# Causal attention: three banks of the maxima join the score ring in the tail, and each block's maxima are turned by one product

## What was changed

Each block's maxima parts lie in 32 columns for every one of the four row tiles (12 used, 20 kept at zero by a memset), so that one product turns all four tiles at once into 128 partitions. The copy to `mrow` is then 128x128 in place of 12x512, and the four stores go by row tile and no longer by head, with pieces of 128 elements in place of 512. Behind the last M item, from step 302 on (`wide`), the score ring has six banks: the three of `pS` and three of `pM`; what is left of the context products uses the fourth bank of `pM`. From there on the value products run in twos, every second step, up to the last two steps.

```diff
+WIDE = NSC + BANKS - 1
...
+        final = order.index(("M", CH * NG - 1))
+        self.wide = self.last_unit_step + 4
+        self.wide_clear = []
         for n, item in enumerate(order):
...
-            self.bank[item], self.clear[item], self.count[item] = n % BANKS, last[n % BANKS], counts[by]
-            last[n % BANKS] = (by, counts[by])
+            bank = n % BANKS if n <= final else BANKS - 1
+            self.bank[item], self.clear[item], self.count[item] = bank, last[bank], counts[by]
+            last[bank] = (by, counts[by])
+            if n == final:
+                self.wide_clear = last[:BANKS - 1]
...
-        mpart = sb("mpart", [P, TB, GRP, 3], BF16, ctx)
-        mrow = sb("mrow", [GRP * 3, L], BF16, ctx)
+        mpart = sb("mpart", [P, CH, 4, 32], BF16, ctx)
+        mrow = sb("mrow", [P, CH, P], BF16, ctx)
...
+        def scores_at(p):
+            past = p - GRP * plan.wide
+            if past < 0 or past % WIDE < NSC:
+                return pS[:, p % NSC if past < 0 else (GRP * plan.wide + past % WIDE) % NSC, :]
+            return pM[:, past % WIDE - NSC, :]
...
-                    for h in range(GRP):
-                        sp.dma_start(QT[ROWS:ROWS + 3, par, h, cols], mrow[3 * h:3 * h + 3, cols]).then_inc(mrow_in[k % 2], 16)
+                    for j in range(4):
+                        cols = slice(512 * (k % CH) + P * j, 512 * (k % CH) + P * j + P)
+                        sp.dma_start(QT[ROWS:ROWS + 3, par, :, cols],
+                                     mrow[32 * j:32 * j + 3 * GRP, k % CH, :]).then_inc(mrow_in[k % 2], 16)
...
+                nc.gpsimd.memset(mpart[:, :, :, :], 0.0).then_inc(s.mpad, 1)
...
+                    part = [mpart[:, k % CH, :, GRP * a:GRP * a + GRP] for a in range(3)]
...
-                        for j in range(4):
-                            src = mpart[:, 4 * (k % CH) + j, :, :].rearrange("p h a -> p (h a)")
-                            last = nc.tensor.transpose(pMb[bank][0:3 * GRP, j * P:(j + 1) * P], src, identb[:, :])
-                        last.then_inc(s.m_mm, 1)
+                        nc.tensor.transpose(pMb[bank][:, 0:P], mpart[:, k % CH, :, :].rearrange("p t n -> p (t n)"),
+                                            identb[:, :]).then_inc(s.m_mm, 1)
...
+                def score_bank(p):
+                    past = p - GRP * plan.wide
+                    if past < 0:
+                        if p >= NSC:
+                            pe.wait_ge(s.head_exp, p - NSC + 1)
+                        return scores_at(p)
+                    if past < NSC:
+                        pe.wait_ge(s.head_exp, p - NSC + 1)
+                    elif past < WIDE:
+                        name, count = plan.wide_clear[past - NSC]
+                        pe.wait_ge(s[name], count)
+                    else:
+                        pe.wait_ge(s.head_exp, p - WIDE + 1)
+                    return scores_at(p)
...
-                        if p >= NSC:
-                            pe.wait_ge(s.head_exp, p - NSC + 1)
-                        last = nc.tensor.matmul(pS[:, p % NSC, lo:512], KT[0:ROWS + 3, par, kt * P:(kt + 1) * P],
+                        into = score_bank(p)
+                        last = nc.tensor.matmul(into[:, lo:512], KT[0:ROWS + 3, par, kt * P:(kt + 1) * P],
...
-                    while summed < n and (n % 2 == 0 or n > plan.last_unit_step):
+                    while summed < n and (n % 2 == 0 or plan.last_unit_step < n < plan.wide or n >= last_step - 1):
...
-                        cols = slice(512 * (k % CH), 512 * (k % CH) + 512)
-                        nc.scalar.copy(mrow[:, cols], pMb[bank][0:3 * GRP, 0:512]).then_inc(s.mrow_out, 1)
+                        nc.scalar.copy(mrow[:, k % CH, :], pMb[bank][:, 0:P]).then_inc(s.mrow_out, 1)
...
-                    nc.scalar.activation(prob[:, n % RING, h, lo:512], pS[:, p % NSC, lo:512], ACT.Exp,
+                    nc.scalar.activation(prob[:, n % RING, h, lo:512], scores_at(p)[:, lo:512], ACT.Exp,
```

More of the change, by code:

```diff
@@ L1303, in stage6 @@
                  "mparts", "m_mm", "mrow_out", "head_mm", "head_exp", "pv", "o_out", "o_mm", "den_out", "o_put",
-                 "vv_init", "norm1", "qchain", "mchain", "first_chain", "first_copied")
+                 "vv_init", "mpad", "norm1", "qchain", "mchain", "first_chain", "first_copied")
         s = Names({n: sem("c_" + n) for n in names})
@@ L1376, in _ @@
                 for k in range(CH * NG):
-                    par, cols = (k // CH) % 2, slice(512 * (k % CH), 512 * (k % CH) + 512)
+                    par = (k // CH) % 2
                     sp.wait_ge(s.mrow_out, k + 1)
@@ L1465, in maxima_parts @@
                 def maxima_parts(k):
-                    tiles = slice(4 * (k % CH), 4 * (k % CH) + 4)
                     pool.wait_ge(s.nmax, k + 1)
@@ L1470, in maxima_parts @@
                         pool.wait_ge(s.m_mm, k - CH + 1)
+                    else:
+                        pool.wait_ge(s.mpad, 1)
                     m = mneg[:, k % 2]
[L1472 to L1476, removed]
+                    part = [mpart[:, k % CH, :, GRP * a:GRP * a + GRP] for a in range(3)]
+                    mch.link(nc.gpsimd.tensor_copy(part[0], m))
+                    mch.link(nc.gpsimd.tensor_tensor(mrem[:, 0], m, part[0], ALU.subtract))
+                    mch.link(nc.gpsimd.tensor_copy(part[1], mrem[:, 0]))
+                    mch.link(nc.gpsimd.tensor_tensor(mrem[:, 1], mrem[:, 0], part[1], ALU.subtract))
+                    nc.gpsimd.tensor_copy(part[2], mrem[:, 1]).then_inc(s.mparts, 1)
                 values_in(0)
@@ L1566, in pair @@
                         if diag:
-                            last = nc.tensor.matmul(pS[:, p % NSC, lo:lo + P], identb[:, :], mask_kq[:, :], start=False,
+                            last = nc.tensor.matmul(into[:, lo:lo + P], identb[:, :], mask_kq[:, :], start=False,
                                                     stop=True)
```

## What the kernel has to compute

```python
h = _rmsnorm(x, ln1_w)
qkv = jnp.einsum('bsh,oh->bso', h, wqkv)
q, k, v = ...            # split, rotary turn of q and k, k and v repeated over the 4 heads of a group
scores = jnp.einsum('bqhd,bkhd->bhqk', q, k) * scale
causal = jnp.tril(jnp.ones((S, S), dtype=bool))
scores = jnp.where(causal[None, None], scores, jnp.finfo(scores.dtype).min)
probs = jax.nn.softmax(scores, axis=-1)
attn = jnp.einsum('bhqk,bkhd->bqhd', probs, v).reshape(B, S, NH * HD)
x = x + jnp.einsum('bso,ho->bsh', attn, wo)
...                      # then the routed experts
```

## Where the time went without the edit

| | |
|---|---|
| time, median of 3 runs | 1731.54 us (1731.52 to 1732.64) |
| profiled execution: its time, its span | 1732.09 us, 1730.4 us |
| TensorE busy (products) | 1628.4 us, 94% of the span |
| VectorE busy | 1166.5 us, 67% |
| ScalarE busy | 932.2 us, 54% |
| GpSimd busy | 553.8 us, 32% |
| turned maxima, first and last copy on ScalarE | 336.1 us, 1169.5 us |

### Profiler output for the unedited kernel

One profiled execution on the slowest core, in us unless ns is written; L12 is line 12 of the kernel. 1 busy time (PEld: TensorE's weight loads), 2 busy tenths in 40 slices (PEclk: granted clock), 3 DMA queues, 4 the chain that ended last, 5 costly groups with the idle time before them and its releaser, 6 DMA issues. The chain is left out here.

```text
span 1730.4 us, 29571 instructions
## 1 busy us (share of the span) xinstructions
PE 1628.4 (94%) x9040; PEld 808.0 (47%) x9040; DVE 1166.5 (67%) x3195; ACT 932.2 (54%) x2069; POOL 553.8 (32%) x842
## 2 busy tenths in 40 slices
PE   7899998899999999999999999999895899999996
PEld 3366665333333433334333343332784455555554
DVE  6632688789888888888888888880685334343342
ACT  6034554256767676676767767668573333333332
POOL 3441238163514203021030300000377344444443
PEclk9899998789999999999999999999895899999999
DMA  5000000303030110302003030000378677777774
GB/s 165 0 7 19 1 2 7 61 3 61 2 62 2 34 30 2 62 2 48 16 1 62 2 58 7 2 1 1 114 234 280 122 128 130 132 128 130 129 126 71
DMA packets 252195, 105.77 MB, mean 61 GB/s; under 512 B 208064, under 2 KB 247880, under 8 KB 252040
## 3 DMA queue, kind: packets, MB, share of 16 engines
q1 hardware_dynamic: 233296, 80.62, 21.8%
q0 software_dynamic: 13392, 18.49, 6.2%
q10 hardware_dynamic: 5352, 4.76, 0.8%
HBM read 30.88 MB, written 23.67 MB: 32 GB/s over the span
## 5 line engine op out<-in xcount | busy, mean ns | idle before, releaser
L1681 ACT ACTIVATE prob<-pS 128x512 f32<-128x512 f32 (+3 forms) x1280 | 583.2, 541 | 263.6 <-PE pS L1567 173.4
L1738 DVE TENSOR_REDUCE mx<-pM 128x1 f32<-128x512 f32 x768 | 501.8, 685 | 68.2 <-PE pM L1547 64.7
L1547 PE MATMUL pM<-KT,QT 96*128 96x512 bf16 (+3 forms) x1280 | 434.2, 357 | 16.2 <-DVE mx L1738 5.5
L1563 PE MATMUL pS<-QT,KT 99*128 99x512 bf16 (+3 forms) x1280 | 421.0, 352 | 5.7 <-ACT prob L1681 2.9
L2444 PE MATMUL bank<-w13T,QKV 128*128 x568 | 257.3, 596 | 15.6 <-ACT QKV L2471 15.6
L1582 PE MATMUL pO<-prob,VV 128*32 128x512 f32 (+3 forms) x2560 | 269.6, 536 | 0.0
L1734 DVE CUSTOM_DVE_ANT_0 junk<-pM,mask_row 128x128 bf16<-128x128 f32 (+3 forms) x512 | 240.2, 484 | 43.3 <-PE pM L1547 42.7
L1547 PEld LDWEIGHTS pM<-KT,QT 96*128 96x128 bf16 x1280 | 124.6, 98 | 208.0 <-DVE mx L1738 81.3
L1472 POOL CAST mpart<-mneg 128x16 bf16<-128x16 f32 x32 | 6.8, 213 | 652.2 <-DVE mneg L1746 652.2
L1563 PEld LDWEIGHTS pS<-QT,KT 99*128 99x128 bf16 x1280 | 123.1, 97 | 184.5 <-ACT prob L1681 142.5
L2504 DVE TENSOR_TENSOR QKV<-QKV,bank 128x512 f32<-128x512 f32 x71 | 48.8, 688 | 235.6 <-issue 200.2
(11 more groups left out here) (356 smaller groups left out, 1952.5 us busy)
## 6 DMA issues: line engine op xcount, KB each, us to landing
raw<-in_ffn_w_dram SPq DMA_DIRECT2D x48, 256.0 KB, 3.9
QKV<-queue SPq DMA_DIRECT2D x71, 136.0 KB, 2.6
out_dram<-x ACTq DMA_DIRECT2D x8, 512.0 KB, 4.8
x<-_attn_hidden_states_dram SPq DMA_DIRECT2D x14, 256.0 KB, 5.3
QKV<-QKV SPq DMA_TRANSPOSE x142, 3.3
QT<-mrow SPq DMA_DIRECT2D x128, 3.0 KB
out_dram<-QKV POOLq DMA_INDIRECT x71, 3.8
wc_s<-in_attn_Wc_dram SPq DMA_DIRECT2D x1, 1024.0 KB, 8.4
```

The costliest lines, as they stand in the source:

```text
L1547: last = nc.tensor.matmul(pM[:, bank, 0:w], QT[0:ROWS, par, h, qt * P:(qt + 1) * P], KT[0:ROWS, par, 512 * part:512 * part + w], start=Tru ...
L1563: last = nc.tensor.matmul(pS[:, p % NSC, lo:512], KT[0:ROWS + 3, par, kt * P:(kt + 1) * P], QT[0:ROWS + 3, par, h, 512 * c + lo:512 * c + ...
L1681: nc.scalar.activation(prob[:, n % RING, h, lo:512], pS[:, p % NSC, lo:512], ACT.Exp, scale=SCALE).then_inc(s.head_exp, 1)
L1738: nc.vector.reduce_max(mx[:, h, qt, part:part + 1], pM[:, plan.bank[item], 0:w], AX.X).then_inc(s.unit_max, 1)
```

## Timing with the edit

The kernel now needs 0.79% less time.

The new kernel takes 1717.65 us (median of 4 runs, 1712.58 to 1718.41) against 1731.53 us before; the ratio is 0.9921, with a 95% interval of 0.9907 to 0.9935. That is 13.9 us less. The forecast was 1723 us with a range of 1716 to 1730.

What follows compares the result with a forecast made beforehand. Attention was taken as TensorE-bound until its last row maximum, then led by ScalarE's exponentials (27.0 us busy of 39.5 us). Gains of 4.5 + 4 - 0.3, about 8 us, gave 1723 us, range 1716 to 1730 us.

Steps and rivals of the forecast that it cites:

- the tail: Attention behind the last row maximum: three more score banks remove most of 0.33 us idle in 17 wide steps, 4.5 us.
- the maxima: Blocks' maxima before the tail: one turned product and a shorter ScalarE copy, 4 us counted for the two together.
- two prices: For the maxima: 5.4 us less on TensorE over 32 blocks, 9 us less in ScalarE's copy.
- The fear that the steps with masks leave TensorE little slack: Wide steps 302 to 319: masked steps limit the gain, so 4.5 us taken in place of 5.6 us.
- The memset and the stores: Extra memset costs about 0.3 us (estimate); smaller pieces of the stores into the query rows should cost nothing.
- The way to a slower kernel: New value product order lowers TensorE's clock: some 15 us lost against 8 gained, 1738 us; chance of slower 0.06.

## Afterwards

### Why the prediction was right, and which terms were too small

The prediction was 1723 us, about 8 us less than before: 4.5 us from the tail, 4 us from the maxima, 0.3 us given back by a memset. The kernel lost 13.9 us (1731.53 to 1717.65); 1717.65 lies inside the range of 1716 to 1730, near its fast end, because both large terms were too small. There are two main causes of the measured gain, about equal. In the tail of attention (from the last copy of the maxima to the last copy of the contexts), six score banks in place of three let the exponentials run almost without a stop: about 6 us of the 7.1 us there. In the main stretch (from the first to the last copy of the maxima), the shorter copy of the maxima on ScalarE, 0.26 us in place of 0.56 us, gave nearly all of 6.9 us, of which about 1 us may be scatter. That the 4 us for the maxima were not further off is in part luck: they were a guess between two prices, and the one on TensorE turned out to be almost nothing.

**The tail: right cause, size too small (4.5 us forecast, 7.1 us measured).** The prediction took the idle time that the trace shows ahead of each step's exponentials, 0.33 us of 2.40 us, for the whole loss. But 2.06 us for four exponentials is not their price when nothing stops them: it ends with a whole exponential of about 0.60 us that no other overlaps. Without a stop they start every 0.477 us, 1.91 us for four. So a step of 2.40 us had 0.49 us to give, not 0.33 us. The trace of the kernel before held nearly this figure: where eight exponentials ran in a row they took 4.03 us, 0.49 us from start to start. The gain came from the last chunk: its 16 steps took 36.4 us before (1174.41 to 1210.78) and 29.4 us after (1167.40 to 1196.77), 7.0 us less or 0.44 us for each. The steps ahead of it gave nothing, because a stop grew: ScalarE was idle 0.36 us when the last chunk began and is now idle 1.26 us, as the score products reach that chunk sooner than the stores of its maxima land. So the chunk's first exponential starts 4.84 us after the copy of the maxima, where it was 4.88 us. The fear that the steps with masks leave TensorE little slack mostly did not come true: in the trace the exponentials go on at about 1.43 us for three, with one gap of 1.62 us. With the maxima's part of the change kept and three banks put back, the tail took 42.1 us, as before (42.2 us); with six banks but value products after every step it took 36.1 us, with six banks and the value products of two steps together 35.1 us.

The Trainium skill, in "Perfetto Trace Analysis", section "Optimization Strategy", says that the same gap repeating on the engine that should be full can mean that there is too little on-chip memory for the next tile; this case's trace agrees: 0.33 us in every 2.40 us, gone with three more banks. The Trainium skill's page "ScalarE: Activation LUTs", section "What ACT_TABLE_LOAD costs", gives an ACTIVATE with immediate scale and bias 186 ns and 0.833 ns for each column, with neighbours overlapping by about 93 ns; by that, an estimate of 0.52 us for 512 columns back to back. The trace before has 0.604 us for one (its mean), and the trace after 0.477 us from start to start in a row; the measurement decides.

**The maxima: the size was too small and the split was wrong (4 us forecast, 6.9 us measured).** The prediction listed 5.4 us for three fewer products of each block on TensorE and 9 us for the shorter copy on ScalarE, and counted 4 us of the two because TensorE and VectorE are nearly full there and ScalarE is not. The steadiest measure of it is the time for a group of four blocks, from one copy of the maxima to the fourth behind it: 106.67 us before, 105.87 us after, good to about 0.02 us. Issuing the one product four times cost 0.03 us in a group (105.90 us); so TensorE, 99% busy by the profile in that stretch, had the time to give at just that place. Putting the copy back to 0.58 us, with one product, cost 0.84 us in a group and brought the main stretch to 834.3 us, as long as before (833.4 us). The copy stands between two exponentials in ScalarE's order, TensorE may be only three score products ahead, and ScalarE's idle time (about 30% of the stretch) lies elsewhere, mostly in waits for score products. A spare copy that nobody waits for, long enough to hold the next exponential back as the long copy does, cost 0.63 us in a group, in a single run: 0.31 us in each of two blocks, where a score product then waits 0.62 us for the exponential in place of 0.31 us, and nothing in the other two. So three quarters of the copy's price come through ScalarE's order. The rest lies in the fourth block, 0.20 us: there the context products use the bank that a long copy frees late, and start 0.74 us after the copy's start, 0.44 us with the short copy. The trace shows this; no run changed the bank alone.

**The memset and the stores: nearly as forecast.** The memset showed no cost: it took 0.52 us on GpSimd at 270.4 us, some 60 us before the first maxima are split, and the first copy of the maxima starts at 336.1 us in both traces. But this start scatters from 330.8 to 336.1 us over the traces, so a cost of 0.3 us would not show there. The smaller pieces of the stores show no cost in the main stretch: no wait for a store stands among the waits of a group. At the one place without slack, the start of the last chunk, the first score product ran 4.35 us after the copy's start (1162.56 to 1166.91), where it was 4.39 us before; the stores are no slower in all, TensorE is done with the steps ahead of it earlier, and this is the stop told above.

**The way to a slower kernel did not come.** Had the new order of value products brought TensorE's clock down, the gain would have been lost; the granted clock of the tail was 1.00, and 0.965 as a mean over the span, against 0.964 before.

### What to carry to other kernels

The idle time in front of a burst is not all that a stop costs: compare the time per step with the number of instructions times their spacing in a run without stops, which any long row of the same instructions in the trace shows. A short instruction on an engine with idle time can still cost its full length where it stands between two links of a chain with few buffers (here 0.32 us in each of two blocks out of four), and an engine that looks full can take more work for next to nothing (here 0.03 us for twelve products); what the share of busy time says of a stretch does not decide at one place. Before a change of this kind, look for who starts right behind the instruction that is to be shortened.

### What was not expected of the hardware

512-wide exponentials from PSUM to SBUF take 0.60 us each in the tail before, and start every 0.477 us in the tail after, where little holds them; so neighbours overlap, and the profile's mean for one is 0.67 us there. Copies of 128x128, 12x512 and 128x512 in bf16 took 0.26, 0.56 and 0.58 us: the columns decide, and the number of partitions hardly counts. Behind such a copy the next exponential started 0.14 us (128x128) and 0.46 us (both others) after the copy's start.
